# Twelve of 24 gate/up weight tiles cast on their way into the first FFN block, and swapped keys made by the load

## What was changed

Tiles 0 to 11 are still cast into scratch by six transfers of two tiles, at six places of the projections. Tiles 12 to 23 are cast straight from the input into their SBUF buffer in the first FFN block, by GpSimd's queue, and each is then stored from the buffer to scratch by the Sync queue, once it has landed. Later blocks load all 24 from scratch as before. The keys are stored once (2048 columns a row, not 3072), and the load makes the swapped copy with two more transfers of 64 partitions each.

```diff
+CONV = 12
...
-    qk_d = nc.dram_tensor("qk_d", [16, 128, 3072], BF16, kind="Internal").ap()
+    qk_d = nc.dram_tensor("qk_d", [16, 128, 2048], BF16, kind="Internal").ap()
...
-    q_conv = [P.sem(f"q_conv{i}") for i in range(12)]
+    q_conv = [P.sem(f"q_conv{i}") for i in range(6)]
+    q_keep = [P.sem(f"q_keep{i}") for i in range(NHT)]
+    q_wgc = [P.sem(f"q_wgc{i}") for i in range(4)]
...
-                row = 2 * blk * 128 * 3072
-                if which == 0:
-                    P.dma("sync", bass.AP(qk_d.tensor, row, [[3072, 128], [128 * 3072, 2], [1, 1024]]),
-                          bass.AP(st, 0, [[2048, 128], [1024, 2], [1, 1024]]), q_qks[blk], *ev)
-                    return
-                P.dma("sync", bass.AP(qk_d.tensor, row + 1024,
-                                      [[3072, 128], [128 * 3072, 2], [1, 1024]]),
-                      bass.AP(st, 0, [[2048, 128], [1024, 2], [1, 1024]]), q_qks[blk], *ev)
-                for half in range(2):
-                    qk_stored[blk] = P.dma(
-                        "sync", bass.AP(qk_d.tensor, row + 2048 + 64 * half * 3072,
-                                        [[3072, 64], [128 * 3072, 2], [1, 1024]]),
-                        bass.AP(st, 64 * (1 - half) * 2048, [[2048, 64], [1024, 2], [1, 1024]]),
-                        q_qks[blk], *ev)
+                row = 2 * blk * 128 * 2048 + 1024 * which
+                qk_stored[blk] = P.dma(
+                    "sync", bass.AP(qk_d.tensor, row, [[2048, 128], [128 * 2048, 2], [1, 1024]]),
+                    bass.AP(st, 0, [[2048, 128], [1024, 2], [1, 1024]]), q_qks[blk], *ev)
...
     def load_qk(G):
-        qk_tok[G] = P.dma("sync", qk[G % 2][:, :], qk_d[G, :, :], q_qk[G % 2],
-                          qk_stored[G // 2], s_done.get(16 * (G - 2) + 15))
+        buf, ready = qk[G % 2], [qk_stored[G // 2], s_done.get(16 * (G - 2) + 15)]
+        P.dma("sync", buf[:, 0:2048], qk_d[G, :, :], q_qk[G % 2], *ready)
+        for lo in (0, 64):
+            qk_tok[G] = P.dma("sync", buf[lo:lo + 64, 2048:3072], qk_d[G, 64 - lo:128 - lo, 1024:2048],
+                              q_qk[G % 2], *ready)
...
     def load_wgu(i):
         ht = i % NHT
-        wgu_tok[i] = P.dma("sync", wgu[i % 4][:, :], gu_bf[ht, :, :], q_wgu[i % 4],
-                           conv_tok[ht // 2], wgu_read.get(i - 4), *(xl_idle if i < 4 else ()))
+        spill = [conv_tok[i - 4]] if CONV <= i - 4 < NHT else []
+        if CONV <= i < NHT:
+            wgu_tok[i] = P.dma("gpsimd", wgu[i % 4][:, :], gu_hbm[ht, :, :], q_wgc[i % 4],
+                               wgu_read[i - 4], *spill)
+        else:
+            wgu_tok[i] = P.dma("sync", wgu[i % 4][:, :], gu_bf[ht, :, :], q_wgu[i % 4],
+                               conv_tok[ht], wgu_read.get(i - 4), *spill, *(xl_idle if i < 4 else ()))
+
+    def keep_wgu(i):
+
+        conv_tok[i] = P.dma("sync", gu_bf[i, :, :], wgu[i % 4][:, :], q_keep[i], wgu_tok[i])
...
                      done, th_read.get(i - 2), *(th_idle if i < 2 else ()))
+        if CONV <= i < NHT:
+            keep_wgu(i)
...
     def convert(c, *waits):
-        conv_tok[c] = P.dma("gpsimd", gu_bf[2 * c:2 * c + 2, :, :], gu_hbm[2 * c:2 * c + 2, :, :],
-                            q_conv[c], *waits)
+        conv_tok[2 * c] = conv_tok[2 * c + 1] = P.dma(
+            "gpsimd", gu_bf[2 * c:2 * c + 2, :, :], gu_hbm[2 * c:2 * c + 2, :, :], q_conv[c], *waits)
...
-    early_conv = {22: 0, 30: 1, 40: 2, 50: 3}
-    later_conv = {(4, 12): 4, (5, 6): 5, (6, 0): 6, (6, 6): 7, (6, 12): 8, (7, 2): 9}
+    early_conv = {22: 0, 34: 1, 46: 2}
+    later_conv = {(4, 14): 3, (5, 12): 4, (6, 10): 5}
...
-    first_block = {2: lambda *w: convert(10, *w), 5: lambda *w: convert(11, *w)}
+    first_block = {}
     for c in range(12):
         first_block[7 + 4 * c // 3] = lambda *w, c=c: load_wd(c, *w)
```

## The program it belongs to

```python
x = L0_attn_x                                    # (16, 2048, 1024) float32
x = x + layernorm(attn(layernorm(x), Mq, Mk, Mv))  # 8 heads, K = 64, V = 128
x = x + layernorm(ffn(layernorm(x), w_gate, w_up, w_down))
# attn: scores (q k^T / 8), softmax over axis=1 (the queries), att @ v
# ffn:  weights are int32 in -127..127, times 1/127; hidden size 3072
#       down(silu(gate(x)) * up(x))
```

## Where the time went without the edit

| | |
|---|---|
| time, median of 3 runs (lowest to highest) | 1765.86 us (1763.91 to 1775.56) |
| the profiled execution: time; span of its slowest core (4) | 1772.76 us; 1771.0 us |
| spans of cores 0 to 7 | 1752.1, 1760.6, 1747.3, 1758.5, 1771.0, 1748.7, 1762.1, 1769.8 us |
| PE busy, core 4 | 1693.3 us (96%) |
| DVE, ACT, POOL busy | 849.6, 854.0, 125.9 us |
| HBM read, written | 260.05 MB, 50.33 MB |
| DMA share by 40 equal slices of 44 us (tenths) | 9899999789934553465435543555255525441421 |
| cast gu_bf<-gu: count, KB written each, median us to landing | 12, 1024, 14.4 |
| load wgu<-gu_bf: the same | 192, 512, 4.2 |

### Its profile

How to read it: one execution, slowest core, us unless ns; L and a number is a source line. 1 busy time by engine, 2 the same in 40 slices (tenths; PEclk the granted TensorE clock), 3 DMA queues, 4 the chain that set the end, 5 groups by cost and what they waited for, 6 DMA issues and landing times.

```text
span 1771.0 us, 31869 instructions; the slowest of 8 cores (1747.3 to 1771.0 us)
## 1 busy us (share of the span) xinstructions
PE 1693.3 (96%) x10912; PEld 799.9 (45%) x10912; DVE 849.6 (48%) x1904; ACT 854.0 (48%) x1447; POOL 125.9 (7%) x245
## 2 busy tenths in 40 slices
PE   5999986998999999999999999999999999999997
PEld 2444442444444444444444444444444444444443
DVE  3434462535454545545454536463646354635433
ACT  3443553655545554555455545554555455552111
POOL 2110010001010001000010001000100010001000
PEclk9999998999999999999999999999999999999999
DMA  9899999789934553465435543555255525441421
GB/s 197 198 201 253 222 224 150 214 189 240 258 123 142 190 159 132 129 199 155 143 114 199 154 159 102 194 150 174 85 185 176 173 93 170 158 162 48 155 95 48
DMA packets 157518, 288.35 MB, mean 163 GB/s; under 512 B 56624, under 2 KB 75056, under 8 KB 156976
## 3 DMA queue, kind: packets, MB, share of 16 engines
q1 hardware_dynamic: 150400, 263.24, 48.5%
q0 software_dynamic: 6960, 23.07, 9.9%
HBM read 260.05 MB, written 50.33 MB: 175 GB/s over the span
## 4 chain that ended last, share of the span: by engine, by line
PE 83%; DVE 6%; DMA 5%; issue 2%; ACT 2%; SPq 1%; POOL 1%; DVEq 0%; POOLq 0%; ACTq 0%
PE F L71 58%; PE Op L71 17%; PE Sp L71 8%; DMA xnT<-xn 2%; DVE bnB L225 1%; DVE bnB L226 1%; DMA wgu<-gu_bf 1%; DMA wk<-mk 1%; ACT E L419 1%; ACT y L244 1%; SPq L78 1%; DMA wd_sb<-wd 1%; DVE th L528 1%; DMA xl<-x 0%; DVE mvB L227 0%
## 5 line engine op out<-in xcount | busy, mean ns | idle before, releaser
L419 ACT ACTIVATE E<-Sp 128x1024 bf16<-128x1024 f32 x512 | 523.8, 1023 | 625.9 <-PE Sp L71 625.7
L71 PE MATMUL F<-x2T,wgu 128*128 128x512 bf16 x3072 | 780.0, 380 | 20.3 <-DVE th L528 16.1
L71 PEld LDWEIGHTS F<-x2T,wgu 128*128 128x128 bf16 x3072 | 256.8, 98 | 307.6 <-issue 109.0
L71 PE MATMUL F<-wd_sb,hT 128*128 128x512 bf16 x1536 | 365.7, 380 | 0.7 <-DMA wd_sb<-wd 0.5
L71 PEld LDWEIGHTS Op<-vt,E 128*128 128x128 bf16 x4096 | 270.9, 98 | 122.5 <-issue 7.8
L71 PE MATMUL Op<-vt,E 128*128 128x128 bf16 x4096 | 313.7, 220 | 0.8 <-DVE vt L429 0.8
L528 DVE SCALAR_TENSOR_TENSOR th<-th,F 128x512 f32<-128x512 f32 x192 | 131.9, 687 | 259.8 <-ACT th L524 259.8
L551 DVE TENSOR_TENSOR hT<-th,F 128x512 bf16<-128x512 f32 x192 | 131.8, 686 | 180.1 <-PE F L71 176.2
L71 PEld LDWEIGHTS F<-wd_sb,hT 128*128 128x128 bf16 x1536 | 137.7, 98 | 157.3 <-issue 23.9
L71 PE MATMUL Sp<-qk 64*128 64x512 bf16 x1024 | 200.1, 387 | 2.4 <-ACT E L419 1.5
L429 DVE TENSOR_SCALAR vt<-vt,rsx 128x1024 bf16<-128x1024 bf16 x256 | 125.4, 490 | 53.9 <-DVE rsx L428 45.9
(11 more groups left out here) (65 smaller groups left out, 832.2 us busy)
## 6 DMA issues: line engine op xcount, KB each, us to landing
wgu<-gu_bf SPq DMA_DIRECT2D x192, 512.0 KB, 4.2
vt<-v_d SPq DMA_DIRECT2D x256, 256.0 KB, 4.6
xl<-x SPq DMA_DIRECT2D x32, 512.0 KB, 9.0
x<-x SPq DMA_DIRECT2D x32, 512.0 KB, 5.9
out<-x SPq DMA_DIRECT2D x32, 512.0 KB, 2.7
gu_bf<-gu POOLq DMA_DIRECT2D x12, 1024.0 KB, 14.4
qk<-qk_d SPq DMA_DIRECT2D x16, 768.0 KB, 6.1
v_d<-vst SPq DMA_DIRECT2D x16, 512.0 KB, 12.0
```

What stands on the lines that cost most here:

```text
L71: "tensor", lambda t: t.matmul(out, lhsT, rhs, start=start, stop=stop),
L419: lambda s: s.activation(e[:, 1024 * c:1024 * (c + 1)], Sp[:, :], AF.Exp, scale=0.125, accum_out=accx[:, a:a + 1]), done, av_tok.get(K - 4))
```

## On the chip

Run time went up by 1.0%.

The changed kernel takes 1788.36 us, median of four executions (lowest 1786.65), against 1769.11 us of the kernel before on the same chip. The ratio is 1.0104, with a 95% interval of 1.0055 to 1.0153: slower by about 18 us.

A forecast was written before the change was run, and what follows sets the result against it. It took transfers, not TensorE, as the limit up to about 495 us. Early idle time won back (-15), idle time won back at 405 to 450 us (-5) and new waits (+26) sum to +6 us: 1772 us, range 1742 to 1800.

The forecast's parts named there:

- forecast of +6 us: Whole kernel: 15 us and 5 us of idle time won back, 26 us of new wait, predicted 1772 us.
- TensorE was limited by transfers there, with a DMA share near 1: Up to about 495 us, where the change acts, transfers and not TensorE are the limit; DMA share near 1.
- 42 us of casting come back at 6.7 us of all engines per MB: Six 1 MB casts leave the early part and return between about 405 and 490 us, beside the down weights' casts.
- at about zero: Between about 405 and 490 us, stores to scratch replace loads from it, at about zero cost.
- -5 + 26 us in the block: 5 of 6.3 us idle between 405 and 450 us come back; the returning casts cost 26 us of new wait.
- 14 us of backlog: Transfer backlog expected to be 14 us less, used in pricing the new wait at 26 us.
- -15 us early: Before the first FFN block, 225 to 315 us on core 4: 15 of 21.8 us of idle TensorE time come back.
- The block takes the casts with only 5 us of new waits: Strongest way to the other side: contended packets outlast their work, early gain stays, first FFN block waits 5 us; about 1748 us.

## Afterwards

### Why the prediction was right in its range, and which terms were off

The main cause: casting 12 of the 24 gate and up tiles inside the first FFN block puts int32 reads and stores into a block that has no room for them. From the block's first gate matmul to its first down matmul ("the stretch") the changed kernel took 162.2 us instead of 136.6 us, mean of the 8 cores. The DMA engines' busy time in it, share times length, rose from 131 to 150 us, where TensorE's is 131 us. With the same 12 loads as plain bf16 copies, all waits and stores in place, the stretch took 147.4 us; as casts that read 16-bit values, half the bytes, 149.9 us; with the casts but without the 12 stores to scratch and the waits for them, 152.5 us. Reading half gives back 12.3 us and leaving out the stores 9.7 us, together 22.0 of the 25.6 us if they add up; the two together weren't run.

The sum of the work isn't the whole cause. Without the stores the engines were busy for 132 us, with plain copies for 133 us, as in the kernel before, and the stretch was still 16 and 11 us longer. When the transfers come, and what waits behind them, must make up that part; no run takes it apart.

The forecast of +6 us had the right sign and a third of the size: +18 us by the ratio. Its range was 58 us wide, and that, more than the sum, made it hold.

**"TensorE was limited by transfers there, with a DMA share near 1": right between 405 and 495 us.** Core 4 had shares of 1.01 and 1.03 before and 1.12 and 1.04 after, and its TensorE lost 28.1 us there instead of 6.8. As the mean of the 8 cores the shares were 1.03 and 0.83 before and 1.09 and 1.03 after: core 4, the late one, showed the second half of that time fuller than it was elsewhere.

**"42 us of casting come back at 6.7 us of all engines per MB": the price held.** After the change GpSimd's queue used 57.2% of 140 us for 12.16 MB, 6.6 us per MB. The reason for the price is the read side. Counting the casts' int32 sources, which are twice what they write, core 4 moved (31.88 + 8.39) MB in 140 us before, 288 GB/s, and (27.15 + 12.16) MB after, 281 GB/s. The rate is about the same (the other queue's transfers rose from 3.3 to 3.5 us per MB, mean of the cores); a tile cast on its way just needs 1 MB of it, and its store another 0.5 MB, where a load from scratch needs 0.5 MB. That stores replace loads "at about zero" was right only against the kernel before: leaving them out, with the waits for them, still gave back 9.7 us.

**"-5 + 26 us in the block": right in sign, 4.6 us short.** The 26 us are close to 42 us of casts less the 14 us of backlog, which are 28; no row gives the 14 us. The stretch grew by 25.6 us, where the two terms give 21. TensorE's waits for gate and up tiles rose from 4.8 to 19.2 us and those for the down weights from 1.9 to 6.6 us, mean of the cores: 19.1 us together, near the sum of the two terms. What the forecast left out is mostly the clock: TensorE's busy time in the stretch rose from 126.5 to 131.0 us, mean of the cores, for the same matmuls. On core 4 the granted clock was 0.81 and 0.85 in the two windows with such waits (a mix of 1.2 and 2.4 GHz), and a gate or up matmul took 400 ns on average (340 to 505 us) instead of 383 (358 to 492 us).

**"-15 us early": the term that was most off.** It took core 4's hole, 16.8 us of idle TensorE while a transpose landed, for the cost of every execution. In the same execution core 5 was busy 44.7 of those 45 us; only cores 4 and 7 had the hole, and they began the first FFN block at 358.0 and 353.9 us, the others at 335.6 to 343.7. The mean start moved by only 6.5 us, from 343.0 to 336.5 us, and in the profiled execution of a kernel that is the same as the one before up to 415 us it was 336.3 us. So on the mean core no early gain is shown. The hole strikes some cores of an execution; the metric, the slowest core, pays for it. Over 17 executions of the kernel before, on one chip, the slowest core's span was 11.8 us above the mean of the 8 (1768.8 against 1757.0 us); on two other chips it was 10.6 us (18 executions) and 7.3 us (4). Over three of the changed kernel it was 4.9 us (1786.3 against 1781.3 us). So the early relief is about 2 to 7 us on the metric, if the narrower spread comes from there, as the starts in the one trace suggest. With the 17 executions the mean core lost 24.4 us and the spread 6.9 us: +17.5 us, the measured 18. These are means over different chips, so the split is good to a few microseconds.

**"The block takes the casts with only 5 us of new waits": didn't happen** (and its terms give 1751 us from 1766 us, not 1748). The new waits were 19.1 us, and the engines' busy time in the stretch rose by 19 us, so the casts' work was real.

**The chain of waits named a symptom.** It showed casts waiting for stores, 28.8 us on core 4, and stores waiting for transposes. With the stores taken from another buffer, so that no cast waited for one, the kernel was no faster (ratio to before 1.0115, against 1.0104), and TensorE waited for late loads of v instead. With the two transposes made plain copies it was still 0.8% slower than before (ratio 1.0079), and the hold of the Sync queue moved to the next load. With the stores on ScalarE's queue it was 2.0% slower than before: the transposes held the Sync queue for 24.6 us instead of 15.1 and the loads of v came late; why they did stays open. Each of these kernels had at least one of the two paths of waits left, through the stores or through the loads of v; none had both cut, so it isn't shown that cutting waits can't help. The part on the keys alone took 1764.11 and 1765.82 us beside 1761.4 us of the kernel before, so the loss isn't there.

### What to carry to other kernels

Price a transfer that casts by its larger side, and add up each stretch by itself: moving the cast into the load saves a pass over scratch, but it moves the int32 read into the one block whose queues were full already. When the chain of waits runs through several queues while the DMA share is 1, expect that cutting one link moves the wait to the next transfer. Here only the kernels with fewer bytes in the stretch were clearly faster than the changed one, and even they didn't win back all of it when their bytes were down to the old sum. For a metric that takes the slowest core, look at the spread of the cores over several executions before a hole on one of them is counted as gain.

### What the runs showed of the hardware

- The conversion in a cast cost little here, and the bytes read cost most. From 360 to 500 us GpSimd's queue moved 12.5 to 12.6 MB (as written), half of it int32 casts of the down weights in every kernel. With the other half as int16 to bf16 casts it took 48.4% of the engines' time, as plain bf16 copies 47.0%, as int32 casts 57.6% (mean of the 8 cores). In the kernel before an int32 cast took 6.7 us of all engines per MB written, so 3.3 us per MB read, and the other transfers took 3.3 us per MB.
- Beside the added int32 casts a single issue on the Sync queue lasted long: 14.46 us for one 256 KB load where the transposes before it were made plain copies (0.3 to 0.6 us is common), and 22.68 us for two transposes, with the stores on ScalarE's queue, that took 6.76 us on the same core before. The Trainium skill, "Perfetto Trace Analysis", section "DMA Instruction — HWDGE (DVE, Sync)", says that the recorded span holds the generation of the descriptors and that their buffer can fill. That fits these rows, but no run here looked at the buffer.
- The rate, casts' sources included, was 288 and 281 GB/s over 140 us on one core with all 8 running, before and after, at DMA shares of 0.93 and 1.01. The Trainium skill, "DMA: Bandwidth & Descriptors", section "Specifications", gives about 358 GB/s as the limit of HBM per core. Over these 140 us neither kernel comes near it on this core; in a single slice of 3.5 us the kernel before passed it (406 GB/s).
